# One pass for both places of a routed row, and combining, turning of weights and queries in one block

## The chip, the cores and the metric

The kernel runs on one core of a Trainium2 chip. The metric is the time of one execution on the device in microseconds (us). Three runs of the kernel before took 2514.4, 2520.49 and 2521.43 us; their median is 2520.49 us. The core has a tensor engine (PE, with its weight loads as PEld), a vector engine (DVE), a scalar engine (ACT), GpSimd (POOL) and a sync engine (SP), which here only issues DMAs. Each engine runs its own list of instructions in order, and they wait for each other through semaphores.

## The reference, cut to what matters

Four sequences of 512 tokens (T = 2048, in 16 tiles of 128 rows) of width 512 pass through two layers. A layer is a gated cross attention to a context and a gated mixture of experts:

```
x = x + g_xattn[0] * xattn0(norm(x), ctx)
x = x + g_ffn[0]   * moe0(norm(x))      # 64 experts, 8 for each token, inner width 192
x = x + g_xattn[1] * xattn1(norm(x), ctx)   # 32 heads of 16, axial rotary positions
x = x + g_ffn[1]   * moe1(norm(x))      # 8 experts, 2 for each token, inner width 512, biases
moe: for each token  sum over its chosen experts e of  weight(e) * expert_e(norm(x))
xattn1: q = rotate(norm(x) @ Wq),  k, v = split(ctx @ Wkv),  softmax attention,  @ Wout
```

A row goes to several experts. The kernel copies it into each chosen expert's region in memory (a place for each choice), runs the experts over blocks of 128 rows of one expert, and writes the results block after block; later each token fetches its results from there (a second place for each choice) and adds them with their weights.

## The kernel before, in words

The stages run one after the other, each in a block of its own that ends on all engines before the next one starts. In us of the profiled span they are: set-up to 36, attention of layer 0 to 176, router of layer 0 to 284, scatter of its rows beside the keys and values of layer 1 to 477, the 64 experts to 873, combining their results beside the turning of layer 1's expert weights to 1070, queries to 1190, attention of layer 1 to 1780, its output to 1857, router of layer 1 to 1935, its scatter to 1985, the 8 experts to 2462, and combining to 2527.

*Router* (`route`, L370). For each tile of 128 tokens DVE finds the best experts, and writes for each choice a row of ones and zeros over the experts (`hot`, L557), whose sum over choices gives the counts. PE turns these into the rank of every token within each expert (`bank_r`). After that, DVE runs `place_choices` (L654) over the 16 tiles in pairs: it builds `hot` again from the expert's number (L663), multiplies it by the table of places (L669) and sums over the experts (L674). Then come the counts, block tables and pads (L606 to L646). The place of a row in its expert's region is region start plus rank; its place among the results is the expert's first block times 128, plus rank. The latter table is made at L622, and its own run of `place_choices` is the function `place_results` (L702), which in layer 0 is the last DVE work of the next block.

*Scatter* (L713 on, the indirect DMA at L724). POOL issues one indirect DMA for each tile and choice, 128 in layer 0, from the places of the first run. In the same block SP and ACT clear the pads (`finish_route`), and PE, DVE, ACT and SP make keys and values of layer 1, whose rotary part is the class `RotaryParts` (L1171 on), used again for the queries: `product` on PE (L1200), `rotate` on DVE (L1226 to L1236), `turn` on PE (L1209), `split` on DVE and ACT (L1244 to L1261), and SP stores the three parts (L1267).

*First combine* (`combine_wide`, L1037). POOL fetches 8 rows' worth of results for each tile (L1058) into four buffers. DVE multiplies and adds them (L1076, L1079), adds the sum to the residual (L1083) and takes its moments (L1085 to L1089). DVE's loop waits through a helper, `hold` (L72), in which the value is in a register. Beside it `turn_narrow_weights` (L1842): SP loads 3 MB of one expert's weights, PE turns them 128 by 128 (L1895), ACT copies them out of PSUM (L1909), SP stores them; two experts are in flight, and nothing in that work needs the combine.

*Queries* (`queries`, L1352). SP loads Wq, POOL scales it (L1379), DVE makes the norm's scales of all 16 tiles and normalises the first batch of four tiles (L1415). PE turns each tile (L1392) and multiplies it with Wq; DVE rotates and splits; the four batches run in a loop.

## Time and profile before

| | us |
|---|---|
| median of three runs | 2520.49 |
| profiled execution | 2528.94 |
| its span, first to last instruction | 2527.2 |
| PE busy | 1739.2 (69%) |
| DVE busy | 1443.0 (57%) |
| ACT busy | 797.5 (32%) |
| POOL busy | 567.8 (22%) |

The profile is of one execution. Its granted TensorE clock is 0.839 of full speed in the mean. Busy shares are means over the stages named above, which have different limits, so the rows that follow are taken stage by stage. An entry such as `x2` says that a row stands for that many instructions; what stands in brackets is the idle time of the engine just before, and what ended it.

### The profile page before, as it was taken

The numbers are of one execution on the slowest core, as the hardware profiler recorded it, in microseconds if no ns is written. First come the engines' busy times: TensorE is split into PE (matmuls) and PEld (weight loads), VectorE is DVE, ScalarE is ACT, GpSimd is POOL, SyncE is SP. The second block draws the span as 40 slices with busy tenths as digits, with TensorE's granted clock in tenths as the row PEclk, the third lists the DMA queues.
The fourth block names the chain that finished last, engine by engine and source line by source line (L and its number), as shares of the span: only waits on it lengthen the run. The fifth ranks groups of instructions, "written<-read, shape, count | busy, mean of one in ns | idle before, by whom it ended". The sixth has DMA issues, their size and how long they took to land. (4 is left out here: it accounts for less than half of the span.)

```text
span 2527.2 us, 39585 instructions
## 1 busy us (share of the span) xinstructions
PE 1739.2 (69%) x7810; PEld 894.5 (35%) x7811; DVE 1443.0 (57%) x3293; ACT 797.5 (32%) x1673; POOL 567.8 (22%) x752
## 2 busy tenths in 40 slices
PE   2876047388888643165499898989681299999990
PEld 1436013255555443132023232323261144444440
DVE  3438425777777667654568777878354033333335
ACT  2321013277777632221055555555010011111100
POOL 0021377433230177500001111111013300000005
PEclk9985568699999966688589999999765599999995
DMA  3022366399996499813656666663202723241106
GB/s 104 0 41 39 125 234 245 103 255 247 247 241 168 154 392 398 339 45 73 83 69 86 84 85 84 85 85 53 77 17 104 314 69 112 108 170 50 45 26 199
DMA packets 230073, 344.63 MB, mean 136 GB/s; under 512 B 32732, under 2 KB 169500, under 8 KB 225820
## 3 DMA queue, kind: packets, MB, share of 16 engines
q1 hardware_dynamic: 145980, 189.81, 29.6%
q0 software_dynamic: 51200, 123.77, 18.4%
q10 hardware_dynamic: 32832, 30.42, 3.6%
q14 instruction: 46, 0.38, 0.0%
q8 instruction: 15, 0.25, 0.0%
HBM read 251.30 MB, written 126.22 MB: 149 GB/s over the span
## 5 line engine op out<-in xcount | busy, mean ns | idle before, releaser
L1707 DVE TENSOR_REDUCE xa_top<-xa_bank_u 128x1 f32<-128x512 f32 x568 | 368.0, 687 | 134.1 <-PE xa_bank_u L1567 124.1
L1683 ACT ACTIVATE xa_p<-xa_bank_s 128x1024 f32<-128x1024 f32 x264 | 258.8, 1022 | 303.4 <-PE xa_bank_s L1587 303.4
L1567 PE MATMUL xa_bank_u<-xa_ks,xa_qs 96*128 96x512 bf16 x568 | 230.7, 424 | 80.1 <-DMA xa_ks<-xa_of_head_wide 45.1
L2027 PE MATMUL ex_bank_h<-ex_w,ex_xT 128*128 x640 | 284.0, 597 | 0.0
L724 POOL DMA_INDIRECT mix_sorted<-rows,kept_mix_place x160 | 176.0, 1100 | 143.5 <-POOLq L373 56.8
L890 PE MATMUL ex_bank_gu<-wide_gate_up,ex_xT 128*128 x768 | 158.9, 330 | 46.0 <-issue 30.6
L1556 POOL DMA_DIRECT2D attendedT<-xa_attended x128 | 62.5, 488 | 519.6 <-DVE xa_attended L1743 510.0
L2106 DVE TENSOR_TENSOR ex_glu<-ex_bank_h,ex_bias 128x512 f32<-128x512 f32 x40 | 27.7, 692 | 255.4 <-PE ex_bank_h L2027 255.4
L1587 PE MATMUL xa_bank_s<-xa_qs,xa_ks 120*128 120x512 bf16 x528 | 170.8, 413 | 1.1 <-ACT xa_p L1683 1.1
L1058 POOL DMA_INDIRECT cb_got<-mix_results,kept_mix_result_place x128 | 138.3, 1080 | 142.1 <-POOLq L787 103.4
L2027 PEld LDWEIGHTS ex_bank_h<-ex_w,ex_xT 128*128 128x128 f32 x640 | 119.6, 192 | 135.6 <-issue 135.6
L1567 PEld LDWEIGHTS xa_bank_u<-xa_ks,xa_qs 96*128 96x128 bf16 x568 | 52.6, 100 | 280.3 <-DVE xa_top L1707 205.9
L2042 PE MATMUL ex_bank_y<-ex_w,ex_innerT 128*128 x320 | 143.9, 592 | 0.8 <-ACT ex_innerT L2081 0.8
L938 ACT ACTIVATE ex_gu<-ex_bank_gu 128x384 bf16<-128x384 f32 x192 | 94.3, 491 | 136.5 <-PE ex_bank_gu L890 129.5
L1599 PE MATMUL xa_bank_o<-xa_p,xa_vs 128*32 128x512 f32 x1024 | 136.6, 606 | 0.0
L1008 DVE CAST ex_ys<-ex_bank_y 128x512 bf16<-128x512 f32 x192 | 131.3, 684 | 5.5 <-DMA mix_results<-ex_ys 4.9
L1895 PE MATMUL tw_bank<-kept_ident,tw_raw 128*128 128x128 f32 x384 | 60.9, 337 | 102.5 <-DMA tw_raw<-in_L_ffn_w_dram 102.5
L2076 ACT ACTIVATE ex_gate<-ex_glu 128x512 f32<-128x512 f32 x40 | 25.2, 630 | 330.1 <-DVE ex_glu L2106 330.1
L905 PE MATMUL ex_bank_y<-wide_down,ex_innerT 96*128 x384 | 115.7, 383 | 16.5 <-ACT ex_innerT L958 14.3
L882 PE MATMUL ex_bank_x<-kept_ident_b,ex_xs 128*128 128x128 bf16 x768 | 76.3, 222 | 47.8 <-DMA ex_xs<-mix_sorted 47.6
L890 PEld LDWEIGHTS ex_bank_gu<-wide_gate_up,ex_xT 128*128 128x128 bf16 x768 | 73.8, 96 | 79.0 <-issue 54.4
L1895 PEld LDWEIGHTS tw_bank<-kept_ident,tw_raw 128*128 128x128 f32 x384 | 59.1, 180 | 104.5 <-issue 104.5
(259 smaller groups left out, 2895.8 us busy)
## 6 DMA issues: line engine op xcount, KB each, us to landing
ex_xs<-mix_sorted SPq DMA_DIRECT2D x192, 128.0 KB, 5.7
mix_results<-ex_ys ACTq DMA_DIRECT2D x192, 128.0 KB, 5.6
tw_raw<-in_L_ffn_w_dram SPq DMA_DIRECT2D x10, 2048.0 KB, 26.5
w1T<-tw_w1T SPq DMA_DIRECT2D x8, 2048.0 KB, 16.6
ex_w<-w1T POOLq DMA_DIRECT2D x8, 2048.0 KB, 9.0
xa_qs<-query_parts SPq DMA_DIRECT2D x108, 128.0 KB, 5.1
xa_ks<-key_parts SPq DMA_DIRECT2D x108, 128.0 KB, 8.6
wide_gate_up<-in_L_ffn_gate_proj_dram POOLq DMA_DIRECT2D x64, 192.0 KB, 5.3
```

Source lines behind the costliest of these rows:

```text
L724: nc.gpsimd.indirect_dma_start(out=mix.sorted, out_offset=bass.IndirectOffsetOnAxis(ap=mix.place[:, t * K + c:t * K + c + 1], axis=0), in_ ...
L890: mm = nc.tensor.matmul(bank_gu[n % 2][:, 0:W], xT[n % U][:, c * P:(c + 1) * P], w[:, :, c, :], start=(c == 0), stop=(c == HC - 1))
L1008: nc.vector.tensor_copy(ys[n][:, :], bank_y[n % 2][:, :]).then_inc(y_ready[n % 2], 1)
L1058: nc.gpsimd.indirect_dma_start(out=got[t % RING][:, c * H:(c + 1) * H], out_offset=None, in_=k.mix0.results, in_offset=bass.IndirectOffset ...
L1567: nc.tensor.matmul(bank_u[u % 2][:, :], qs[0:PART_ROWS, at + j * P:at + (j + 1) * P], ks[0:PART_ROWS, at:at + S], start=True, stop=True).t ...
L1587: mm = nc.tensor.matmul(bank_s[n][:, c * S:(c + 1) * S], ks[:, tile:tile + P], qs[:, at:at + S], start=True, stop=True)
L1599: mm = nc.tensor.matmul(bank_o[half][j * VW:(j + 1) * VW, :], vs[:, at:at + VW], p[half * QUAD + j][:, c * S:(c + 1) * S], start=(c == 0), ...
L1683: nc.scalar.activation(p[half * QUAD + j][:, n * 2 * S:(n + 1) * 2 * S], bank_s[n][:, :], ACT.Exp).then_inc(exp_ready, 1)
L1707: nc.vector.tensor_reduce(top[:, j * HG + h:j * HG + h + 1], bank_u[u % 2][:, :], AX_X, ALU.max).then_inc(unit_used, 1)
L1895: mm = nc.tensor.transpose(bank[(n * G + g) % BANKS][:, c * P:(c + 1) * P], raw[n][:, g * H + c * P:g * H + (c + 1) * P], k.ident[:, :])
L2027: mm = nc.tensor.matmul(bank_h[n % 2][:, half * I1:(half + 1) * I1], xT[n % 2][:, c * P:(c + 1) * P], w1[:, ds(slot * UP + c * W + half * ...
L2042: mm = nc.tensor.matmul(bank_y[:, :], innerT[:, c * P:(c + 1) * P], w2[:, ds(slot * DN + c * H, H)], start=(c == 0), stop=(c == HC - 1))
```

## The change

**Router.** `hot` of all 16 tiles is kept (in bf16). The counts and tables now come straight behind the weights. The table of results holds, for each token and expert, the expert's first block times 2048 plus the rank. One pass over the tiles multiplies the kept `hot` by it and sums (L650, L656 of the kernel after); five operations on all choices at once then split the number into both places (L659 to L666). `place_choices` and `place_results` are gone, in both layers, and the router's memory except zeros and pads is given back at its end.

**One block.** `combine_and_query` takes the place of `combine_wide`, `turn_narrow_weights` and `queries`. Its lists are written out without loops, with constants in nearly all waits. DVE combines the four tiles of the first batch, and then for each batch makes its scales, normalises, and combines one tile of the next batch between the steps of the rotation. PE turns weights in units of 1 MB (three for each expert, 24 in all), six units ahead of the first batch and six within each of the first three. SP loads a unit's successor (three units on) as soon as it is turned, and stores it when ACT has copied it. Wq is loaded and scaled at the start of the block, ahead of POOL's first fetch.

**Layout.** The turned weights lie as units of 128 by 2048, and the experts of layer 1 read the first matrix as two of them.

The order on DVE before, in the combine: the end of a tile (names with cb are of the combine; REGISTER_ALU and ISA are the register and wait instructions between).

```order
L1079 ISA
L1079 SCALAR_TENSOR_TENSOR cb_mixed<-cb_got,kept_mix_weights,cb_total 128x512
L74 ISA
L1083 ISA
L1083 SCALAR_TENSOR_TENSOR kept_xres<-cb_mixed,kept_gates,kept_xres 128x512
L1085 BN_STATS cb_stats<-kept_xres 128x6
L74 REGISTER_ALU
L1087 BN_AGGR cb_fresh_moments<-cb_stats 128x2
L74 REGISTER_ALU
L1089 ISA
L1089 COPY kept_moments<-cb_fresh_moments 128x2
L74 ISA
```

And after (cq is the new block; rp the rotation within it):

```order
L1329 TENSOR_SCALAR cq_total<-cq_got,kept_mix_weights 128x512
L1334 SCALAR_TENSOR_TENSOR cq_total<-cq_got,kept_mix_weights,cq_total 128x512 x6
L1334 SCALAR_TENSOR_TENSOR cq_mixed<-cq_got,kept_mix_weights,cq_total 128x512
L1338 SCALAR_TENSOR_TENSOR kept_xres<-cq_mixed,kept_gates,kept_xres 128x512
L1341 BN_STATS cq_stats<-kept_xres 128x6
L1344 BN_AGGR cq_moments<-cq_stats 128x2
L1155 TENSOR_TENSOR cq_rp_by_cos<-cq_rp_bank,kept_cos_of 128x512
L1160 TENSOR_TENSOR cq_rp_by_sin<-cq_rp_bank,kept_sin_of 128x256 x2
L1165 TENSOR_TENSOR cq_rp_rotated<-cq_rp_by_cos,cq_rp_by_sin 128x512
```

The register and wait instructions between the operations of a tile are gone from the list, and a tile of the next batch stands ahead of the rotation of this one.

The order on PE before, in the loop of the queries (q_bank_n turns a tile, q_rp_bank is the product with Wq, q_rp_bank_t turns the rotated tiles):

```order
L1392 MATMUL q_bank_n<-kept_ident,q_normed 128x128 x4
L1400 REGISTER_ALU
L1198 ISA
L1200 MATMUL q_rp_bank<-q_wq,q_normedT 128x512 x4
L1400 REGISTER_ALU
L1198 ISA
L1200 MATMUL q_rp_bank<-q_wq,q_normedT 128x512 x4
L1204 ISA
L1209 MATMUL q_rp_bank_t<-kept_ident,q_rp_rotated 128x128 x16
```

And after (cq_bank_w turns a unit of weights, 16 transposes each):

```order
L1289 MATMUL cq_bank_w<-kept_ident,cq_raw 128x128 x96
L1298 MATMUL cq_bank_n<-kept_ident,cq_normed 128x128 x8
L1129 MATMUL cq_rp_bank<-cq_wq,cq_normedT 128x512 x4
L1289 MATMUL cq_bank_w<-kept_ident,cq_raw 128x128 x16
L1298 MATMUL cq_bank_n<-kept_ident,cq_normed 128x128 x4
L1129 MATMUL cq_rp_bank<-cq_wq,cq_normedT 128x512 x4
L1289 MATMUL cq_bank_w<-kept_ident,cq_raw 128x128 x16
L1298 MATMUL cq_bank_n<-kept_ident,cq_normed 128x128 x4
L1129 MATMUL cq_rp_bank<-cq_wq,cq_normedT 128x512 x4
L1289 MATMUL cq_bank_w<-kept_ident,cq_raw 128x128 x16
L1129 MATMUL cq_rp_bank<-cq_wq,cq_normedT 128x512 x4
L1289 MATMUL cq_bank_w<-kept_ident,cq_raw 128x128 x16
L1138 MATMUL cq_rp_bank_t<-kept_ident,cq_rp_rotated 128x128 x16
L1289 MATMUL cq_bank_w<-kept_ident,cq_raw 128x128 x32
```

A weight unit stands now behind each product of a batch, and two more behind the turning of the rotated tiles.

The order on DVE before, in the router: the end of the first run over the choices and what follows.

```order
L674 TENSOR_REDUCE rt_place_f<-rt_hot 128x8
L74 REGISTER_ALU
L674 REGISTER_ALU
L674 TENSOR_REDUCE rt_place_f<-rt_hot 128x8
L659 REGISTER_ALU
L659 COMPARE_AND_BRANCH
L676 TENSOR_SCALAR kept_mix_place<-rt_place_f 128x128
L606 COPY rt_count<-rt_bank_c 64x1
L607 TENSOR_TENSOR rt_pad_at<-rt_bank_d,rt_region_at 1x64
```

And after, the end of the one pass and what follows:

```order
L656 TENSOR_REDUCE rt_packed<-rt_picked 128x8
L656 ISA
L656 TENSOR_REDUCE rt_packed<-rt_picked 128x8
L646 REGISTER_ALU
L646 COMPARE_AND_BRANCH
L659 CAST rt_packed_i<-rt_packed 128x128
L661 TENSOR_SCALAR rt_rank_i<-rt_packed_i 128x128
L662 TENSOR_SCALAR rt_packed<-rt_packed 128x128
L664 SCALAR_TENSOR_TENSOR kept_mix_place<-rt_expert_at,rt_rank_i 128x128
L666 SCALAR_TENSOR_TENSOR kept_mix_result_place<-rt_rank_i,rt_packed 128x128
```

The counts stood behind the pass and stand now ahead of it; behind it both places come out of one sum.

```diff
+RANKS = 2048
...
+        hot = sb("hot", [P, NT * K * E], BF16)
...
-            nc.vector.tensor_tensor(place[:, :].rearrange("p (t e) -> p t e", e=E),
-                                    bank_r[:, 0:NT * E].rearrange("p (t e) -> p t e", e=E),
-                                    region_at[:, :].unsqueeze(1).to_broadcast([P, NT, E]), ALU.add).then_inc(place_step, 1)
...
-            place_choices(nc, k, dve, mix, routed, place, mix.place, choice_step, place_ready, held)
...
+            nc.vector.tensor_scalar(first_block[:, :], bank_l[1][:, 0:E], float(RANKS), None, ALU.mult).then_inc(place_step, 1)
+            dve.wait_ge(rank_made, 1)
+            dve.wait_ge(place_step, 1)
+            nc.vector.tensor_tensor(block_and_rank[:, :].rearrange("p (t e) -> p t e", e=E),
                                     bank_r[:, 0:NT * E].rearrange("p (t e) -> p t e", e=E),
-                                    result_region_at[:, :].unsqueeze(1).to_broadcast([P, NT, E]), ALU.add).then_inc(result_step, 1)
+                                    first_block[:, :].unsqueeze(1).to_broadcast([P, NT, E]), ALU.add).then_inc(place_step, 1)
...
+            dve.wait_ge(place_step, 2)
+            dve.sem_inc(picked_out, 2)
+            with dve.Fori(0, NT // 2) as m:
+                for n in range(2):
+                    t = 2 * m + n
+                    dve.wait_ge(picked_out, t + 1)
+                    nc.vector.tensor_tensor(choice_view(picked[n][:, :]), choice_view(hot[:, ds(t * K * E, K * E)]),
+                                            block_and_rank[:, ds(t * E, E)].unsqueeze(1).to_broadcast([P, K, E]),
+                                            ALU.mult).then_inc(picked_in, 1)
+                for n in range(2):
+                    t = 2 * m + n
+                    hold(dve, picked_in, t + 1, held)
+                    nc.vector.tensor_reduce(packed[:, ds(t * K, K)], choice_view(picked[n][:, :]), AX_X, ALU.add).then_inc(picked_out, 1)
+            dve.wait_ge(picked_out, NT + 2)
+            nc.vector.tensor_copy(packed_i[:, :], packed[:, :]).then_inc(choice_step, 1)
+            dve.wait_ge(choice_step, 1)
+            nc.vector.tensor_scalar(rank_i[:, :], packed_i[:, :], RANKS - 1, None, ALU.bitwise_and).then_inc(choice_step, 1)
+            nc.vector.tensor_scalar(packed[:, :], packed[:, :], float(BLK) / RANKS, None, ALU.mult).then_inc(choice_step, 1)
+            dve.wait_ge(choice_step, 3)
+            nc.vector.scalar_tensor_tensor(mix.place[:, :], expert_at[:, :], float(mix.region), rank_i[:, :],
+                                           ALU.mult, ALU.add).then_inc(choice_step, 1)
+            nc.vector.scalar_tensor_tensor(mix.result_place[:, :], rank_i[:, :], 1.0 - float(BLK) / RANKS, packed[:, :],
+                                           ALU.mult, ALU.add).then_inc(choice_step, 1)
...
-def place_results(nc, k, mix, tag, routed, stack, block):
...
-            pe.wait_ge(self.left_ready, b * HC + g + 1)
+            pe.wait_ge(self.left_ready, b * HC + g + 1 + HC - self.turn_banks)
...
+    def rotate(self, nc, k, dve, b, tiles=range(TB)):
+        for j in tiles:
...
+def combine_and_query(nc, k):
...
+        raw = [sb(f"raw{n}", [P, HC * H], F32) for n in range(UNITS3)]
+        turned_w = [sb(f"turned_w{n}", [P, HC * H], F32) for n in range(UNITS3)]
+        bank_w = [ps(f"bank_w{n}", [P, H]) for n in range(2)]
...
+        @block.gpsimd
+        def _(pool):
+            pool.wait_ge(w_loaded, 16)
+            nc.gpsimd.tensor_scalar(wq[:, :], wq[:, :], float(D1) ** -0.5, None, ALU.mult).then_inc(w_scaled, 1)
+            for t in range(NT):
+                if t >= RING:
+                    hold(pool, mix_added, t - RING + 1, held_p)
+                for c in range(K0):
+                    nc.gpsimd.indirect_dma_start(
+                        out=got[t % RING][:, c * H:(c + 1) * H], out_offset=None, in_=k.mix0.results,
+                        in_offset=bass.IndirectOffsetOnAxis(ap=k.mix0.result_place[:, t * K0 + c:t * K0 + c + 1], axis=0)
+                    ).then_inc(got_rows[t % RING], 16)
...
+        @block.sync
+        def _(sp):
+            raws = (k.L1_w1, 0), (k.L1_w1, 1), (k.L1_w2, 0)
...
+            for u in range(E1 * UNITS3):
+                e, n = u // UNITS3, u % UNITS3
+                if e + 1 < E1:
+                    sp.wait_ge(w_turned, (u + 1) * HC)
+                    load(e + 1, n)
+                store(e, n)
+                if u >= UNITS and (u + 1) % UNITS == 0:
+                    rot.sync(sp, (u + 1) // UNITS - 2)
+            rot.sync(sp, NB - 1)
+            for n in range(UNITS3):
+                sp.wait_ge(w_stored[n], E1 * 16)
...
+        @block.tensor
+        def _(pe):
+            def turn_weights(u):
+                if u >= E1 * UNITS3:
+                    return
+                e, n = u // UNITS3, u % UNITS3
+                pe.wait_ge(raw_loaded[n], (e + 1) * 16)
+                for c in range(HC):
+                    done = (e * UNITS3 + n) * HC + c
+                    need(pe, w_kept, done - 1)
+                    for g in range(HC):
+                        mm = nc.tensor.transpose(bank_w[c % 2][:, g * P:(g + 1) * P],
+                                                 raw[n][:, g * H + c * P:g * H + (c + 1) * P], k.ident[:, :])
+                    mm.then_inc(w_turned, 1)
...
+            pe.sem_inc(normedT_made, TB)
+            rot.start_tensor(pe)
+            for u in range(UNITS):
+                turn_weights(u)
+            pe.wait_ge(w_scaled, 1)
+            for b in range(NB):
+                turn(b, 0)
+                for j in range(TB):
+                    pe.wait_ge(normedT_kept, b * TB + j + 2)
+                    if j + 1 < TB:
+                        turn(b, j + 1)
+                    rot.product(nc, pe, b, j, lambda c: normedT[j % 2][:, c * P:(c + 1) * P],
+                                lambda c: wq[:, c * H:(c + 1) * H], HC)
+                    turn_weights((b + 1) * UNITS + j)
+                rot.turn(nc, k, pe, b)
+                for u in range(TB, UNITS):
+                    turn_weights((b + 1) * UNITS + u)
...
+        @block.vector
+        def _(dve):
+            def combine(t):
+                n = t % TB
+                hold(dve, got_rows[n], (t // RING + 1) * 16 * K0, held)
+                for c in range(K0):
...
+                        dve.wait_ge(sum_step, t * K0 + c)
+                        if c == K0 - 1:
+                            need(dve, mix_added, t)
+                        nc.vector.scalar_tensor_tensor(mixed[:, :] if c == K0 - 1 else total[:, :], row, w, total[:, :],
+                                                       ALU.mult, ALU.add).then_inc(sum_step, 1)
...
+            def scales(b):
...
+            def normalise(b):
...
+            rot.start_vector(dve)
+            for j in range(TB):
+                combine(j)
+            for b in range(NB):
+                scales(b)
+                normalise(b)
+                if b + 1 < NB:
+                    combine((b + 1) * TB)
+                rot.rotate(nc, k, dve, b, range(2))
+                if b + 1 < NB:
+                    combine((b + 1) * TB + 1)
+                rot.rotate(nc, k, dve, b, range(2, TB))
+                if b + 1 < NB:
+                    combine((b + 1) * TB + 2)
+                rot.split(nc, dve, b)
+                if b + 1 < NB:
+                    combine((b + 1) * TB + 3)
...
+        @block.scalar
...
+            def keep_weights(u):
+                if u >= E1 * UNITS3:
+                    return
+                e, n = u // UNITS3, u % UNITS3
+                need(act, w_stored[n], e * 16)
+                for c in range(HC):
+                    act.wait_ge(w_turned, u * HC + c + 1)
+                    nc.scalar.activation(turned_w[n][:, c * H:(c + 1) * H], bank_w[c % 2][:, :], ACT.Copy).then_inc(w_kept, 1)
...
-                for to, of in ((w1[:, n * UP:(n + 1) * UP], k.w1T[ds(e, 1)].rearrange("a p n -> (a p) n")),
-                               (w2[:, n * DN:(n + 1) * DN], k.w2T[ds(e, 1)].rearrange("a p n -> (a p) n")),
+                for to, of in ((w1[:, n * UP:(n + 1) * UP].rearrange("p (u n) -> p u n", u=2),
+                                k.wT[ds(e, 1), 0:2].rearrange("a u p n -> (a p) u n")),
...
-                    place_results(nc, k, k.mix0, "pr0", routed, stage, block)
...
-        with ExitStack() as stage, nc.Block() as block:
-            combine_wide(nc, k, stage, block)
-            turn_narrow_weights(nc, k, stage, block)
+        combine_and_query(nc, k)
         clear_spent(nc)
-        queries(nc, k)
```

## Rows read from the trace of the kernel before

**Rows 1.** Busy time by stage: stretch, length, PE PEld DVE ACT POOL, PEclk, DMA share, GB/s.
```profile
284.00:477.00 193.00, 73.31 (x192) 34.56 (x192) 83.70 (x149) 31.24 (x56) 144.81 (x128) 0.68 0.61 212
873.00:1070.00 197.00, 60.95 (x384) 59.08 (x384) 121.54 (x193) 50.68 (x97) 138.28 (x128) 0.64 0.98 373
1058.10:1068.30 10.20, 0.00 (x0) 0.00 (x0) 7.54 (x12) 0.00 (x0) 0.00 (x0) 0.50 0.44 163
1070.00:1190.00 120.00, 80.44 (x256) 41.47 (x256) 61.11 (x117) 28.34 (x51) 5.39 (x1) 0.84 0.18 61
```

**Rows 2.** DVE in the first router: start us, duration us, line, what.
```profile
246.82 1.29 DVE L663 TENSOR_TENSOR rt_hot<-kept_iota,rt_expert_at 128x512 f32<-128x512 f32 x2 [0.43 <-DVEq L658]
275.96 0.15 DVE L606 COPY rt_count<-rt_bank_c 64x1 f32<-64x1 f32 x1
282.76 0.33 DVE L646 TENSOR_TENSOR kept_mix_rows_at<-rt_unused,rt_bank_d 1x192 int32<-1x192 f32 x1
```

**Rows 3.** Groups by line and shape: busy us, mean ns, idle before.
```profile
L674 DVE TENSOR_REDUCE rt_place_f<-rt_hot 128x512 f32 x32 | 20.3, 676 | 0.0
L563 DVE TENSOR_REDUCE rt_chosen<-rt_hot 128x512 f32 x14 | 13.6, 1017 | 0.0
L1079 DVE SCALAR_TENSOR_TENSOR cb_total<-cb_got,kept_mix_weights,cb_total 128x512 f32<-128x512 bf16 x96 | 72.1, 751 | 22.1 <-DVE cb_total L1079 18.4 <-DVE cb_total L1076 3.7
L1895 PE MATMUL tw_bank<-kept_ident,tw_raw 128*128 128x128 f32 x384 | 60.9, 337 | 102.5 <-DMA tw_raw<-in_L_ffn_w_dram 102.5
```

**Rows 4.** POOL, DVE and SP at the end of the scatter, in order.
```profile
439.95 0.97 POOL L724 DMA_INDIRECT mix_sorted<-rows,kept_mix_place  x1 [0.30 <-issue]
446.22 3.28 POOL L724 DMA_INDIRECT mix_sorted<-rows,kept_mix_place  x1 [0.30 <-issue]
447.37 1.29 DVE L669 TENSOR_TENSOR rt_hot<-rt_hot,rt_result_place 128x512 f32<-128x512 f32 x2
467.78 3.28 POOL L724 DMA_INDIRECT mix_sorted<-rows,kept_mix_place  x1 [0.31 <-issue]
477.56 2.39 SPq L836 DMA_DIRECT2D ex_xs<-mix_sorted  x4
```

**Rows 5.** POOL at the start of the first combine.
```profile
874.78 1.02 POOL L1058 DMA_INDIRECT cb_got<-mix_results,kept_mix_result_place  x1 [103.39 <-POOLq L787]
894.36 1.38 POOL L1058 DMA_INDIRECT cb_got<-mix_results,kept_mix_result_place  x1 [0.30 <-issue]
```

**Rows 6.** First and last DVE rows of the first combine.
```profile
890.48 0.49 DVE L1076 TENSOR_SCALAR cb_total<-cb_got,kept_mix_weights 128x512 f32<-128x512 bf16 x1 [18.69 <-DMA cb_got<-mix_results,kept_mix_result_place]
...
1068.04 0.17 DVE L1089 COPY kept_moments<-cb_fresh_moments 128x2 f32 x1 [0.24 <-DVE cb_fresh_moments L1087]
```

**Rows 7.** DVE and POOL in the last combine's first tile.
```profile
2469.01 0.75 DVE L2184 SCALAR_TENSOR_TENSOR cb_total<-cb_got,kept_mix_weights,cb_total 128x512 f32<-128x512 f32 x1
2469.13 0.67 POOL L2162 COPY cb_at_tile<-kept_mix_result_place 128x2 int32<-128x2 int32 x1
2469.80 0.75 DVE L2189 SCALAR_TENSOR_TENSOR cb_final<-cb_total,kept_gates,kept_xres 128x512 f32<-128x512 f32 x1
```

**Rows 8.** The query stage, from its weights to the next stage's start.
```profile
1074.38 5.39 POOL L1379 TENSOR_SCALAR q_wq<-q_wq_raw 128x2048 f32<-128x2048 f32 x1 [22.62 <-DMA q_wq_raw<-in_L_xattn_Wq_dram]
1079.89 1.92 DVE L1415 TENSOR_SCALAR q_normed<-kept_xres,kept_moments,kept_rstd 128x512 f32<-128x512 f32 x4 [8.01 <-PEq L1384]
1091.95 7.03 PE L1200 MATMUL q_rp_bank<-q_wq,q_normedT 128*128 128x512 f32 x16
...
1185.23 1.47 DVE L1249 TENSOR_TENSOR q_rp_part<-q_rp_left,q_rp_part 128x512 bf16<-128x512 f32 x2
1191.13 2.73 SPq L1510 DMA_DIRECT2D xa_qs<-query_parts  x6
```

**Rows 9.** DMA issues of the page: KB each, median us to landing.
```profile
tw_raw<-in_L_ffn_w_dram SPq DMA_DIRECT2D x10, 2048.0 KB, 26.5
```

**Rows 10.** DVE in the second router.
```profile
1916.22 0.40 DVE L663 TENSOR_TENSOR rt_hot<-kept_iota,rt_expert_at 128x16 f32<-128x16 f32 x2 [0.43 <-DVEq L658]
```

More of the change, by code:

```diff
@@ L373, in route @@
     with ExitStack() as stack:
-        sb, _, sem = stage_memory(nc, kept, tag)
-        _, ps, _ = stage_memory(nc, stack, tag)
+        kept_sb, _, sem = stage_memory(nc, kept, tag)
+        zeros = kept_sb("zeros", [P, H], mix.rows_type)
+        pad_at = kept_sb("pad_at", [1, mix.experts], I32)
+        sb, ps, _ = stage_memory(nc, stack, tag)
         E, K, R = mix.experts, mix.chosen, mix.rows_type
@@ L386, in route @@
         best_at = [sb(f"best_at{n}", [P, 8], U32) for n in range(2)]
-        hot = [sb(f"hot{n}", [P, K * E], F32) for n in range(2)]
+        hot = sb("hot", [P, NT * K * E], BF16)
+        picked = [sb(f"picked{n}", [P, K * E], F32) for n in range(2)]
         all_best = sb("all_best", [P, NT * K], F32)
@@ L556, in choose @@
                     dve.wait_ge(best_step, first * 4 + 6 + 2 * n)
-                    nc.vector.tensor_tensor(choice_view(hot[n][:, :]), k.iota[:, 0:E].unsqueeze(1).to_broadcast([P, K, E]),
+                    nc.vector.tensor_tensor(choice_view(hot[:, ds(t * K * E, K * E)]), k.iota[:, 0:E].unsqueeze(1).to_broadcast([P, K, E]),
                                             expert_at[:, ds(t * K, K)].unsqueeze(2).to_broadcast([P, K, E]),
@@ L1216, in start_vector @@
         dve.sem_inc(self.part_ready[2], HC)
-    def rotate(self, nc, k, dve, b):
-        for j in range(TB):
+    def rotate(self, nc, k, dve, b, tiles=range(TB)):
+        for j in tiles:
             n, i = j % 2, b * TB + j
@@ L1243, in split @@
                 dve.wait_ge(self.part_ready[2], b * HC + g + 1)
-                nc.vector.tensor_tensor(self.left[g][:, :], self.bank_t[g][:, :], self.parts[0][:, g * S:(g + 1) * S],
+                nc.vector.tensor_tensor(self.left[g][:, :], self.bank_t[g % self.turn_banks][:, :], self.parts[0][:, g * S:(g + 1) * S],
                                         ALU.subtract).then_inc(self.left_ready, 1)
@@ L2027, in up @@
                         mm = nc.tensor.matmul(bank_h[n % 2][:, half * I1:(half + 1) * I1], xT[n % 2][:, c * P:(c + 1) * P],
-                                              w1[:, ds(slot * UP + c * W + half * I1, I1)], start=(c == 0), stop=(c == HC - 1))
+                                              w1[:, ds(slot * UP + (half * HC + c) * I1, I1)], start=(c == 0), stop=(c == HC - 1))
                 mm.then_inc(h_made, 1)
@@ L2262, in flamingo_layers @@
                 finish_route(nc, k, k.mix1, "fr1", routed, stage, block)
-                place_results(nc, k, k.mix1, "pr1", routed, stage, block)
                 scatter_rows(nc, k, k.mix1, "sc1", stage, block)
```

357 lines of the change are left out of this document (119 added, 238 removed).

## The prediction

> **What bounds the kernel now.** I read the busy time by stage first, then the rows of each touched stage in order of time. The stages stand behind each other, so a stage is worth the way from its first row to the next stage's first. In the scatter's stage [rows 1] POOL is busy for 144.8 of 193 us and no other engine for half; its last rows and SP's first load of the next stage [rows 4] show that POOL ends it. In the combine's stage [rows 1] no engine is above 70%, but the DMA engines stand at 0.98 and 373 GB/s: they carry POOL's fetched rows and 50 MB of weights read and written. The query stage [rows 1] is the reverse: DMA 0.18, PE 80 and DVE 61 of 120 us. The routers run on DVE alone over the choices [rows 2].
>
> **First router, -9.7 us.** Before, the pass over the choices lasts from 246.82 to 275.96 us, 29.1 us or 3.6 for each of eight pairs of tiles, in three parts of about 1.2: build, multiply, sum [rows 2]. The counts follow, from 275.96 to 283.09, 7.1 us. After, the counts begin about where the first addition of places stood, 245.4 (estimate, 1.4 ahead of the pass), and end at 252.6. The pass without its first part takes 8 x 2.4 = 19.2, its start 0.4 and the five unpacking operations 1.2 (estimates from the small rows of that chain): 273.4, against 283.1. Two things no row shows. The product of a bf16 by an f32 operand: the nearest is the 751 ns of the multiply-add over bf16 rows [rows 3] against 0.64 a tile here, so 16 x 0.1 = +1.6 at worst and, if bf16 were read at twice the pace, -5. The strided sum that reads `hot`: 1017 ns against 676 for the same elements read in order [rows 3]; it stays strided, so it can give at most 16 x 0.34 = -5.4 if bf16 eases it. I take 0 for both: the rows that read bf16 show no gain.
>
> **Scatter, -16.8 us.** The fetches of POOL take 0.97 us and follow at 1.28; while DVE runs the second pass over the choices, seven take 3.28 and follow at 3.59 [rows 4]. Two two-input passes back to back (build and multiply) hold them until the sum begins: the fetch of 446.22 ends at 449.50, 0.84 behind the multiply that ends at 448.66. With that pass gone the seven cost 7 x (3.59 - 1.28) = 16.2 less, and the two ahead of them 0.6. The last ends at 454.2 instead of 471.06. What is late next: the keys' last store, begun where DVE's second pass began at about 443, and landed before 450 by the 6.5 us from the last fetch's end to the next stage's first load (estimate), so POOL still ends the stage. The Trainium skill's page "SBUF — State Buffer", section "Who interferes with whom", speaks against this term: it has an exclusive port pair for instructions with two SBUF inputs, but infers that a tensor_tensor leaves descriptor generation alone. By that the term would be nothing and the sum 16.8 smaller; the 3.28 here says otherwise, and I go by it.
>
> **Combine, weights and queries in one block, -48.3 us.** Before, from 874.08 (where POOL's block opens, 0.7 ahead of its first fetch [rows 5]) to 1191.13 [rows 8]: 317 us.
> Start: Wq's load and POOL's scaling now stand ahead of the first fetch: 5.39 [rows 8] and a load of about 4.8, so +10.2, first fetch at 885.0.
> First batch: the first tile's rows were there 15.7 us after the first fetch (890.48 - 874.78) [rows 5, 6]; tiles followed every (1068.2 - 10.1 - 890.5)/15 = 11.2 us, as fetches take 0.96 or, started inside a multiply-add, 1.38, plus 0.30. So the fourth tile is there at 885.0 + 15.7 + 33.6 = 934.3. A tile was 10.1 us on DVE with 7.54 busy [rows 1], since each multiply-add waited 0.23 (22.1/96) on a register [rows 3]. Where the wait is a constant the gap is 0.04: 2469.80 - 2469.01 - 0.75 [rows 7]. Without the copy of moments and with ten such gaps a tile is 7.8. First batch combined: 942.1.
> Batches: a query batch has (61.1 - 1.1)/4 = 15.0 of DVE busy [rows 1], with gaps 15.9 (estimate); scales 2.0 (six small operations at the 0.35 of the counts' chain); four tiles of the next batch 31.2. DVE waits for PE between the first two rotated tiles: a product is 3.5 (7.03/2) [rows 8], a unit of weights 60.9/24 = 2.5 [rows 3], turning a tile 0.6 (estimate): 6.6 for each tile against a rotation of 2.1, so 4.5, and 1.6 more ahead of the fourth: 6.1. Together 55.2, three times: 165.6.
> Last batch: 2.0 + 28.6 (the mean of the four, (1186.7 - 1079.9)/4 = 26.7 [rows 8], with its own normalising), and 4.4 to the next stage as now. End: 942.1 + 165.6 + 30.6 + 4.4 = 1142.7, against 1191.1.
> What hides the rest: 32 fetches are 40 to 54 us in a batch of 55, just hidden. The bytes (25 read, 25 written for weights, 17 of rows, 6 of query parts) are 74 MB in 269 us, 275 GB/s against 373 reached. If DVE's gaps stayed at 0.23, +20.
>
> **Second router, -3.3 us.** Eight pairs lose a part of 0.40 and its gap, 8 x 0.45 = 3.6 [rows 10], and the addition's 0.3; unpacking takes back 0.6 (both estimates). There the second pass ran beside undisturbed fetches and hid; nothing for it. The experts' new layout has the same bytes: 0.
>
> **Sum.** -9.7 - 16.8 - 48.3 - 3.3 = -78.1. The profiled execution took 2528.94 (span 2527.2 and 1.7 around it), 8.5 above the median 2520.49; so 2450.8 on its own clock, and 2442 beside the median.
>
> **Rivals.**
> 1. *The fused block is limited by weights or by PE's clock* (22%). Each unit needs its slot's reload, and three slots are in flight: 26.5 us to landing [rows 9] and 2.5 to turn give 58 for six units, 3 a batch over my 55; at 35 us landing, 75 a batch, +60. For it: today PE waits 102.5 us for those loads [rows 3]. Against: the stage then moves 373 GB/s, and units would ask for 275. Or PE stays at the lower level, as its mean in today's combine is 0.64 [rows 1]: products and units double, 6.1 us of waits become about 20, +42. Against: PE is busier than in the query stage (0.84). Time 2465 to 2500.
> 2. *DVE's denser combine locks POOL out* (6%): gaps of 0.04 may not let a fetch in, as in the scatter. Then about one fetch gets through in each chain of 7.8 us, a batch takes some 68 and the start 13 more: +51, 2493. Against: POOL's copy of 2469.13 lies inside a multiply-add, and ends at 2469.80, before the next has begun [rows 7]; one 0.04 gap was enough.
> 3. *Slower than before* (4%): the round trip of a weight unit decides. SP is one queue, in which a reload stands behind the stores and behind the landing of the query parts; ACT's copies wait for a store of the slot to land, and PE's products wait behind a unit that has not come. From 41 us for a round trip (three batches at 82 or more) the whole gain is lost; at 48, 96 a batch, +122: 2564. Against: loads of 3 MB land in 26.5 today in a full queue.
> 4. *The change doesn't overlap* (4%): the block takes 317 again and the rest 30 is eaten by one of the above: 2515 to 2527.
> 5. *More than forecast* (6%): DVE never waits for PE (-18), bf16 eases the router (-5): 2419 and below.
> 6. *The scatter's slow fetches have another cause than DVE's second pass* (3%): then 2442 + 16.8 = 2459. For it: they are also the last of their stage. Against: the 0.84 above, and all seven at one length.
>
> **How the numbers follow.** The forecast as worked out (2420 to 2465) has 55%, rivals 1 to 6 have 22, 6, 4, 4, 6 and 3%. The likeliest gives 2442. From 2414 to 2495 about 85% lie: the low end takes rival 5, the high end rivals 1 and 2; what is left out is 3 and 4 and the tails. A measurement of this kernel can tell about 0.3% (7.5 us) from no change; faster by more than that 0.92, within it 0.04, slower 0.04.
>
> **What would show it.** Right: no fetch of the scatter above 1.6 us and the stage's end 26 us earlier than now; multiply-adds of the combine 0.79 apart; batches of the new block 55 apart and the next stage's first load 268 us after its opening; PE's idle time ended by DVE's normalising or by ACT, hardly by weight loads. Wrong: PE idle before units for weight loads (rival 1 or 3), products of 7 us at a granted clock of 0.5, or fetches of several us beside DVE's chains (rival 2).

## The result, and the profile after

The kernel after takes 2427.34 us (median of four runs, 2421.51 to 2432.2), the kernel before 2517.44 us (four runs). The ratio is 0.9641, with a 95% interval of 0.9612 to 0.9669: 90 us less, where 78 were forecast (2442 us). The profiled execution took 2421.51 us, its span 2420.0.

Stage by stage, from one first row to the next, the two profiled executions compare so:

| stage | before | after | change | forecast |
|---|---|---|---|---|
| router of layer 0, to its last DVE row | 108.5 | 99.0 | -9.5 | -9.7 |
| scatter, to the first load of the 64 experts | 194.5 | 175.5 | -19.0 | -16.8 |
| the 64 experts | 396.5 | 393.2 | -3.3 | 0 |
| combine, weights and queries | 317.1 | 255.4 | -61.7 | -48.3 |
| attention of layer 1 | 595.6 | 585.3 | -10.3 | 0 |
| router of layer 1 | 78.0 | 75.4 | -2.6 | -3.3 |

The touched stages give -92.8. The 64 experts and the attention are unchanged code. Over all profiles of this document they take 393.2 to 397.0 and 579.1 to 595.8 us, so their -3.3 and -10.3 are no effect of the change; the medians, which differ by 90, hardly contain them.

Rows of DVE after, in the router (start, duration, line): the one pass, and the last of the unpacking, which answer to [rows 2].

```profile
254.29 1.29 DVE L650 TENSOR_TENSOR rt_picked<-rt_hot,rt_block_and_rank 128x512 f32 x2
255.50 1.27 DVE L656 TENSOR_REDUCE rt_packed<-rt_picked 128x512 f32 x2
...
274.41 0.28 DVE L666 SCALAR_TENSOR_TENSOR kept_mix_result_place<-rt_rank_i,rt_packed 128x128 int32<-128x128 int32 x1
```

A multiply of the bf16 `hot` by f32 takes as long as one of two f32, 1.29 for two, and the strided sum that reads `hot` takes 1015 ns, against 1017 [rows 3]. So of the bounds put on these two unknowns (+1.6, -5 and -5.4) none came into play.

The end of the scatter after (POOL's last fetch, which is one of its indirect DMAs, and SP's first load of the next stage), which answers to [rows 4]:

```profile
442.73 0.96 POOL L707 DMA_INDIRECT mix_sorted<-rows,kept_mix_place  x1 [0.31 <-issue]
450.15 1.74 SPq L819 DMA_DIRECT2D ex_xs<-mix_sorted  x3
```

No fetch of that stage is above 1.6 us now, and the next stage begins 6.5 us behind the end of the last, as before.

The new block by stretches (length; busy PE, PEld, DVE, ACT, POOL; granted clock; DMA share; GB/s): the whole, its first batch, the three batches that overlap, and the last. They answer to [rows 1].

```profile
843.35:1098.73 255.38, 147.70 (x640) 96.65 (x640) 181.38 (x312) 82.73 (x150) 144.97 (x129) 0.74 0.80 292
843.35:910.40 67.05, 19.96 (x96) 15.76 (x96) 29.50 (x44) 14.86 (x25) 49.05 (x42) 0.55 0.89 329
910.40:1063.10 152.70, 106.90 (x480) 70.13 (x480) 135.69 (x236) 59.65 (x111) 95.92 (x87) 0.81 0.87 319
1063.10:1098.73 35.63, 20.84 (x64) 10.75 (x64) 16.18 (x34) 8.23 (x14) 0.00 (x0) 0.81 0.32 109
```

DVE is as busy as before, 181 us against 183 in the two old stages together; what went is idle time, which was 134 us in their 317 and is 74 in the 255 now. In the middle stretch DVE is busy for 135.7 of 152.7 us: it sets the pace. What it waits for in the whole block, by group (busy us, mean ns, then idle time ahead and what ended it):

```profile
L1334 DVE SCALAR_TENSOR_TENSOR cq_total<-cq_got,kept_mix_weights,cq_total 128x512 f32<-128x512 bf16 x96 | 72.2, 752 | 3.4
L1155 DVE TENSOR_TENSOR cq_rp_by_cos<-cq_rp_bank,kept_cos_of 128x512 f32<-128x512 f32 x16 | 10.9, 684 | 21.0 <-PE cq_rp_bank L1129 20.9
L1329 DVE TENSOR_SCALAR cq_total<-cq_got,kept_mix_weights 128x512 f32<-128x512 bf16 x16 | 7.7, 481 | 38.4 <-DMA cq_got<-mix_results,kept_mix_result_place 38.4
```

The idle time between multiply-adds is 3.4/96 = 0.04 us, where it was 0.23 [rows 3]. The 38.4 us for fetched rows lie in the first batch alone. Of the 21.0 us for products 11.7 lie in the last batch, where DVE has no tile to combine between the rotations, so 9.3 in the three that overlap. A batch begins with the first row of its scales; here it is for batches 0, 1 and 3, with the one wait of size in batch 0:

```profile
910.45 0.17 DVE L1348 TENSOR_SCALAR cq_veps<-cq_moments 128x4 f32<-128x4 f32 x1
...
926.52 0.69 DVE L1155 TENSOR_TENSOR cq_rp_by_cos<-cq_rp_bank,kept_cos_of 128x512 f32<-128x512 f32 x1 [2.84 <-PE cq_rp_bank L1129]
...
961.12 0.17 DVE L1348 TENSOR_SCALAR cq_veps<-cq_moments 128x4 f32<-128x4 f32 x1
...
1063.10 0.17 DVE L1348 TENSOR_SCALAR cq_veps<-cq_moments 128x4 f32<-128x4 f32 x1
```

A batch is (1063.10 - 910.45)/3 = 50.9 us. The page's DMA issues have the weight units (KB each, median us to landing), which answer to [rows 9]:

```profile
cq_raw<-in_L_ffn_w_dram SPq DMA_DIRECT2D x24, 1024.0 KB, 12.3
wT<-cq_turned_w SPq DMA_DIRECT2D x24, 1024.0 KB, 13.8
```

### The profile page after: what moved, and what is told of

It reads as the page before. It is cut to its first block and busy times, and to the rows that moved or that the text cites. A ratio compares the mean times of both kernels' runs of the same rounds, so it can differ in the third digit from the quotient of the medians.

```text
span 2420.0 us, 38178 instructions
## 1 busy us (share of the span) xinstructions
PE 1736.0 (72%) x7810; PEld 889.4 (37%) x7811; DVE 1395.3 (58%) x3171; ACT 800.4 (33%) x1676; POOL 551.2 (23%) x752
## 5 line engine op out<-in xcount | busy, mean ns | idle before, releaser
L707 POOL DMA_INDIRECT mix_sorted<-rows,kept_mix_place x160 | 157.1, 982 | 130.1 <-issue 51.1
L2094 DVE TENSOR_TENSOR ex_glu<-ex_bank_h,ex_bias 128x512 f32<-128x512 f32 x40 | 27.7, 692 | 256.2 <-PE ex_bank_h L2015 256.2
L2015 PEld LDWEIGHTS ex_bank_h<-ex_w,ex_xT 128*128 128x128 f32 x640 | 119.6, 192 | 135.7 <-issue 135.7
L1646 PE MATMUL xa_bank_s<-xa_qs,xa_ks 120*128 120x512 bf16 x528 | 163.8, 398 | 2.1 <-ACT xa_p L1742 2.0
L1243 POOL DMA_INDIRECT cq_got<-mix_results,kept_mix_result_place x128 | 139.6, 1091 | 38.9 <-issue 38.9
L1129 PE MATMUL kv_rp_bank<-kv_wkv,kv_ctx_tile 128*128 128x512 f32 x64 | 37.7, 719 | 101.0 <-ACT kv_ctx_tile L1490 101.0
L974 DVE COPY ex_xT<-ex_bank_x 128x512 bf16<-128x512 bf16 x192 | 80.6, 420 | 18.5 <-PE ex_bank_x L865 18.4
## 6 DMA issues: line engine op xcount, KB each, us to landing
cq_raw<-in_L_ffn_w_dram SPq DMA_DIRECT2D x24, 1024.0 KB, 12.3
```

The source lines that it names most:

```text
L707: nc.gpsimd.indirect_dma_start(out=mix.sorted, out_offset=bass.IndirectOffsetOnAxis(ap=mix.place[:, t * K + c:t * K + c + 1], axis=0), in_ ...
L1243: nc.gpsimd.indirect_dma_start(out=got[t % RING][:, c * H:(c + 1) * H], out_offset=None, in_=k.mix0.results, in_offset=bass.IndirectOffset ...
L1646: mm = nc.tensor.matmul(bank_s[n][:, c * S:(c + 1) * S], ks[:, tile:tile + P], qs[:, at:at + S], start=True, stop=True)
L2015: mm = nc.tensor.matmul(bank_h[n % 2][:, half * I1:(half + 1) * I1], xT[n % 2][:, c * P:(c + 1) * P], w1[:, ds(slot * UP + (half * HC + c) ...
```

## The experiments

**The one pass alone.** The kernel after, with `combine_and_query` taken back (cut to the lines of its caller; the old functions and the old layout of the weights come back with them):

```diff
-        combine_and_query(nc, k)
+        with ExitStack() as stage, nc.Block() as block:
+            combine_wide(nc, k, stage, block)
+            turn_narrow_weights(nc, k, stage, block)
+        clear_spent(nc)
+        queries(nc, k)
```

> The one pass for both places alone; combining, turning of weights and queries stay as before. Theory (the two halves add up, and the scatter's slow fetches come from DVE's second pass): the router 9.5 us shorter, the scatter's stage 19, the second router 2.6, so -31 us, a ratio of 0.988, and no fetch of the scatter above 1.6 us. Rival (the fetches are slow at the end of the scatter for another reason): they stay at 3.3 us and the change is -12 us, 0.995. On the attention of layer 1, which is not touched and was 595.6 us in the profile of before and 585.3 in that of after: if that difference is between executions, it can come out anywhere from 585 to 596 here; if it is handed down by the new block, 596.

Measured: 2491.62 us, ratio 0.9912 (0.9877 to 0.9946), which is 22 us less (the medians differ by 25). In its profile router and scatter together are 275.2 us, against 302.9 before and 274.5 after, and no fetch is slow. The stages came out as in the theory. The ratio alone says less: the interval just holds the theory's 0.988 and just leaves out the rival's 0.995. The attention was 595.8.

**The block alone.** The kernel before, with `combine_and_query` for the three (the same lines the other way round).

> The fused block alone; the router and the second pass beside the scatter stay as before. Theory: the block is 255 us instead of 317, so -62 us, a ratio of 0.9755, and with the -31 of the other half the whole 0.964. Rival (the halves interact, as the block takes over a state of clock or of queues from the stages ahead): a ratio above 0.98 or below 0.97. Attention of layer 1: 585 us if the block hands the difference down, else 585 to 596.

Measured: 2461.16 us, ratio 0.9784 (0.9744 to 0.9823). The block is 255.9 us long, as in the kernel after. The two halves' product, 0.9912 x 0.9784 = 0.970, and the whole, 0.964, lie within their intervals' reach; the stages add up (-27.7 and -61.2). The attention was 595.7 behind the new block, so that block doesn't hand a shorter one down.

This run also shows what ended the scatter's stage. The second pass is still there, from DVE's row at 440.36 on. The fetches happened to be ahead, and only the last two were held; others beside the same pass were not:

```profile
440.36 1.29 DVE L663 TENSOR_TENSOR rt_hot<-kept_iota,rt_expert_at 128x512 f32<-128x512 f32 x2
441.57 0.96 POOL L724 DMA_INDIRECT mix_sorted<-rows,kept_mix_place  x1 [0.30 <-issue]
445.83 1.50 POOL L724 DMA_INDIRECT mix_sorted<-rows,kept_mix_place  x1 [0.30 <-issue]
447.63 3.29 POOL L724 DMA_INDIRECT mix_sorted<-rows,kept_mix_place  x1 [0.30 <-issue]
451.22 3.29 POOL L724 DMA_INDIRECT mix_sorted<-rows,kept_mix_place  x1 [0.30 <-issue]
469.27 0.23 DVE L676 TENSOR_SCALAR kept_mix_result_place<-rt_place_f 128x128 int32<-128x128 f32 x1
473.31 1.74 SPq L836 DMA_DIRECT2D ex_xs<-mix_sorted  x3
```

POOL is done at 454.51, and the next stage begins at 473.31, 3.8 us behind the end of DVE's last row. So here DVE's pass, behind the keys, ended the stage. Router and scatter are 300.9 us, only 2 less than before with its seven slow fetches. In the kernel before the two were nearly a tie: the last fetch ended at 471.06 and the stage 6.5 us later, at 477.56 [rows 4], while DVE's pass, which ended at 471.67, would by the same 3.8 us have ended it at about 475.5. The held fetches cost some 2 us of the 19. The run with constant waits, below, agrees: five fetches held, POOL done at 464.92, and the next stage again 3.8 us behind the end of DVE's pass.

**Constant waits alone.** The kernel before, with its combine written out:

```diff
-        with dve.Fori(0, NT // RING) as i:
+        for i in range(NT // RING):
...
-                        hold(dve, sum_step, t * K0 + c, held)
+                        dve.wait_ge(sum_step, t * K0 + c)
```

> The kernel before, with one edit: its combine is written out with constant waits, so that a tile takes DVE 7.8 us and not 10.1; queries and weights stay in stages of their own. Theory (that stage is bound by POOL's fetches and the DMA engines, tiles come every 11.2 us, so DVE's waits were hidden there, and the whole gain of the block is from overlap): only the last tile is shorter, -2 to -3 us, a ratio of 0.999. Rival (the register waits set the pace of the combine): 16 x 2.3 = -37 us, 0.985.

Measured: 2517.89 us, ratio 0.9996 (0.9969 to 1.0022). DVE's groups in it:

```profile
L1079 DVE SCALAR_TENSOR_TENSOR cb_total<-cb_got,kept_mix_weights,cb_total 128x512 f32<-128x512 bf16 x96 | 72.2, 752 | 3.4
L1076 DVE TENSOR_SCALAR cb_total<-cb_got,kept_mix_weights 128x512 f32<-128x512 bf16 x16 | 8.3, 518 | 65.5 <-DMA cb_got<-mix_results,kept_mix_result_place 65.5
```

The gaps went from 22.1 to 3.4 us, and the wait for fetched rows took their place (32.2 before, 65.5 here). The two old stages together took 314.2 us instead of 317.1, as the theory has it. So denser waits are worth next to nothing where the fetches set the pace. What they are worth in the new block, where DVE sets it, no run shows by itself; the forecast put 20 us. The attention of this run was 584.7 behind the old stages: it varies between executions whatever stands ahead. Over all profiles here it lies between 579.1 and 595.8, and the granted clock goes with it (the kernel before, and a run of the kernel after with additions on DVE; columns as above):

```profile
1191.10:1786.70 595.60, 488.26 (x2444) 157.86 (x2444) 431.86 (x784) 276.24 (x296) 63.17 (x132) 0.88 0.57 78
```

```profile
1097.60:1676.60 579.00, 472.01 (x2444) 152.06 (x2444) 429.70 (x784) 275.05 (x296) 62.78 (x132) 0.90 0.58 80
```

PE's busy time differs by as much (488 and 472 us, at 0.88 and 0.90), DVE's by 2 us and ACT's by 1. Why the clock differs, no run shows.

**What holds a fetch: five runs that leave it open.** In each, 12 instructions of DVE stand behind the keys in the kernel after, beside the last fetches; their results are not used. First, additions of two SBUF tiles:

```diff
+        for i in range(12):
+            if i >= 4:
+                dve.wait_ge(aside_step, i - 3)
+            nc.vector.tensor_tensor(aside[i % 4][:, :], k.xres[:, 0:H], k.xres[:, H:2 * H], ALU.add).then_inc(aside_step, 1)
```

> The kernel after, with 12 additions of two SBUF tiles (128x512 f32) put back to back on DVE behind the keys, beside the last fetches of the scatter; their results are not used. Theory (a DVE instruction with two SBUF inputs holds off the fetch until it ends, and back to back they leave no gap): one fetch waits for nearly all of the 12 x 0.6 = 7.3 us, a row of 7 to 8 us, and POOL's last fetch ends some 6.5 us later than in the kernel after (450 instead of 443.7 us). Rival (a tensor_tensor leaves the fetches alone): all fetches stay at 0.96 to 1.5 us.

Measured, POOL and DVE in order (ten of the twelve lie in the window):

```profile
430.06 6.28 DVE L1487 TENSOR_TENSOR kv_aside<-kept_xres 128x512 f32<-128x512 f32 x10
431.28 1.50 POOL L707 DMA_INDIRECT mix_sorted<-rows,kept_mix_place  x1 [0.30 <-issue]
433.08 0.96 POOL L707 DMA_INDIRECT mix_sorted<-rows,kept_mix_place  x1 [0.30 <-issue]
```

One fetch takes 1.50, the others 0.96 among the same additions. The theory's fetch of 7 to 8 us did not come: a fetch does not wait for a whole row of such additions. The same place with sums over one input:

> The kernel after, with 12 sums over one SBUF tile (128x512 f32, one input) put back to back on DVE behind the keys, beside the last fetches of the scatter; their results are not used. Theory (only two SBUF inputs hold off a fetch): fetches stay at 0.96 to 1.0 us beside them and POOL's last one ends at 443.7 us as in the kernel after. Rival (any busy DVE holds them off): a row of 7 to 8 us.

Measured: 0.96 beside them (1.34 for one that began in the keys' last operation). Then the two properties that the second pass has and the additions lack, a result written over an input (`aside = aside * x`), and inputs that repeat elements (`is_equal` of a row of 64 and of eight numbers):

> The kernel after, with 12 multiplies on DVE behind the keys, beside the last fetches of the scatter, each of which writes over one of its two SBUF inputs as the multiply of the second pass did; their results are not used. The additions into a third tile held no fetch for more than 1.5 us. Theory 1 (writing over an input makes the hold): a fetch of 3 us or more among them. Theory 2 (operands that repeat elements, as in the second pass, make it): all fetches stay below 1.6 us.

> The kernel after, with 12 comparisons on DVE behind the keys, beside the last fetches of the scatter, whose two SBUF inputs repeat elements (a row of 64 eight times, and eight numbers 64 times each) as the build of the second pass did; their results are not used. Theory 2 (operands that repeat elements hold the fetch): one fetch of 3 us or more among them. Theory 1 (writing over an input does): all fetches stay below 1.6 us.

Measured: at most 1.13 us among the multiplies and 0.96 among the comparisons (1.34 for one that began ahead of them); neither theory's 3 us came. Last, the first run's additions without waits and signals:

> The kernel after, with 12 additions of two SBUF tiles on DVE behind the keys, as in the first run of this kind, but without a wait or a signal between them; their results are not used. With waits they followed at 0.62 to 0.63 us and held no fetch for more than 1.5 us; the second pass of before followed at 0.60 and held seven for 3.3. Theory (what holds a fetch is that DVE's two-input instructions follow with no gap at all): they follow at 0.60 here and one fetch takes 6 to 8 us. Rival (it is something else in the second pass): all fetches stay below 1.6 us, and the cause stays open.

Measured: they follow at 0.62 as before, not at 0.60, and the longest fetch is again 1.50.

What in the second pass (a loop with pairs of builds, multiplies and sums) holds a fetch for 3.3 us stays open, and a rival is untested. The pass itself did not hold every fetch. Of those that began beside it, seven of nine in the kernel before, five of nine in the run with constant waits and two of six with the block alone took 3.28 or 3.29 us, the others 0.96 to 1.51. The first held one began 3.6, 7.3 and 7.3 us behind the start of the pass, and each held one 0.02 to 0.05 us behind the start of a pair of builds; yet one that began 0.03 behind such a start took 1.48. The twelve instructions last only 7.2 to 7.6 us. So it may be the moment at which a fetch begins, or a longer stretch of work on DVE, and not the kind of instruction; these five runs can't tell. For the time it matters little, as the block-alone run shows.

**What still waits in the block.** The weight units in another order on PE, and ACT's copies with them: none behind the first product, three behind the turning of the rotated tiles.

```diff
-                    turn_weights((b + 1) * UNITS + j)
+                    if j >= 1:
+                        turn_weights((b + 1) * UNITS + j - 1)
                 rot.turn(nc, k, pe, b)
-                for u in range(TB, UNITS):
+                for u in range(TB - 1, UNITS):
```

> The kernel after, with one edit of order on PE and ACT: of a batch's six weight units none stands behind the first product, one behind each of the other three, and three behind the turning of the rotated tiles. Theory (DVE sets the pace of a batch, and its only wait of size is the 2.8 to 3.2 us for the second tile's product, behind which a unit stands ahead): those waits go, three batches of 48 instead of 50.9, -9 us, a ratio to before of 0.9605. Rival (the units' loads and stores set the pace): the wait moves to the units and the batch stays at 51, 0.964.

Measured: 2421.6 us, ratio 0.9632 (0.9576 to 0.9687); the block is 253.4 us, 2 less instead of 9. DVE's waits for products fell from 21.0 to 12.4 us, as expected, and the first two batches took 48.5 and 48.3 us. The third took 54.1, because a new wait came. DVE and ACT at the scales behind it:

```profile
1007.13 0.17 DVE L1349 TENSOR_SCALAR cq_veps<-cq_moments 128x4 f32<-128x4 f32 x1
1009.82 1.09 ACT L1400 ACTIVATE cq_turned_w<-cq_bank_w 128x512 f32<-128x512 f32 x2 [4.46 <-DMA wT<-cq_turned_w]
...
1013.20 0.18 DVE L1351 RECIPROCAL cq_rough<-cq_deviation 128x4 f32<-128x4 f32 x1 [5.90 <-ACT cq_deviation L1406]
```

ACT's square root, which the reciprocal waits for, stands behind the copies of the third unit, and these wait until the slot they write to has been stored. ACT works through its list in order, and so a store of weights held up the norm.

Wq not scaled by POOL; ACT's copy of the turned tile takes the factor:

```diff
-            nc.gpsimd.tensor_scalar(wq[:, :], wq[:, :], float(D1) ** -0.5, None, ALU.mult).then_inc(w_scaled, 1)
...
+                    nc.scalar.activation(normedT[j % 2][:, :], bank_n[:, :], ACT.Copy, scale=float(D1) ** -0.5).then_inc(normedT_kept, 1)
```

> The kernel after, with one edit: Wq is not scaled by POOL ahead of its first fetch; ACT multiplies by the same factor while it copies the turned tiles. Theory (the first batch is bound by the fetches, which start 10.7 us after the block's opening because of the load and the scaling): the first batch is combined 10 us earlier, -10 us, a ratio to before of 0.960. Rival (the first batch waits for the prologue of six weight units, which PE ended at about 892 in the kernel after, and the DMA engines are at 0.89 there): -3 us or less, 0.963.

Measured: 2418.25 us, ratio 0.9615 (0.9566 to 0.9664); the block is 245.5 us, 9.9 less, and the first batch is combined 56.7 us after the opening instead of 67.1. DVE's wait for fetched rows fell from 38.4 to 28.0 us. So the first batch is bound by the fetches, and the load and scaling of Wq ahead of them were paid in full. Both edits together:

> Both edits, of the units' order and of the scaling. Theory: they add up, -19 us to the kernel after, a ratio to before of 0.9565, about 2408 us. Rival (with DVE's waits gone POOL's fetches or the weights' loads become the bound): as the better of the two alone, 0.960.

Measured: 2408.47 us, ratio 0.9567 (0.9519 to 0.9615), the block 242.0: on the theory's number, though the root of one batch was again late (3.65 us). Two units behind the fourth product and two behind the turning, with the scaling on ACT:

> The kernel after, with the scaling moved to ACT's copy, and the six weight units of a batch placed otherwise: none behind the first product, one behind the second and third, two behind the fourth, two behind the turning of the rotated tiles as in the kernel after. In the run with three units behind the turning, DVE's waits for products fell from 21 to 12 us, but its norm scales of one batch took 7.1 us instead of 1.4, as ACT's square root stood behind the copies of those units. Theory: with two behind it ACT is free in time as in the kernel after, DVE's waits stay low, a batch takes 48 us and the block 237 us (255 less 10 less 8.5), a ratio to before of 0.956. Rival (the fourth product's two units delay the turning of the rotated tiles instead): a batch of 50 or more, the block 244 us or more, 0.960.

Measured: 2409.27 us, ratio 0.9557 (0.9531 to 0.9584). The first row of the scales of the first and of the last of its four batches:

```profile
900.41 0.17 DVE L1348 TENSOR_SCALAR cq_veps<-cq_moments 128x4 f32<-128x4 f32 x1
...
1047.77 0.17 DVE L1348 TENSOR_SCALAR cq_veps<-cq_moments 128x4 f32<-128x4 f32 x1
```

A batch is (1047.77 - 900.41)/3 = 49.1 us and the block 239.9, between theory and rival; the root comes in time in each batch. The interval lies below that of the kernel after (0.9612 to 0.9669): this version beats both kernels, the one after by 0.7% in medians (2409.27 against 2427.34). From the one with three units behind the turning it can't be told apart.

## Why the prediction was right, and where it was not

The direction and the order of the terms held; the sum was 12 us short by the medians, and two steps missed.

*First router.* The sum of 9.7 came out at 9.5. Counted from the stage's first row, the chain of counts began 0.6 us later than estimated, as it now waits for PE's counts, which stand behind the ranks on PE's list. Most of this was made good where 0.4 had been put for the start of the pass, which follows the chain at once.

*Scatter.* The size was near (16.8 against 19.0), but the step that the held fetches are the price missed most of the cause. POOL did end the stage in the profile of before, yet by 2 us only: with the fetches long done, the block-alone run still waits for the pass on DVE, behind the keys. The forecast weighed POOL's last fetch, which ended at 471.06 [rows 4], and not the end of DVE's last row at 471.67. Both went with the same edit, so the number came near by luck, as far as the mechanism goes. The step that two-input instructions hold a fetch until the sum begins fits the seven held ones, and not the two unheld ones (1.08 and 1.51) that began beside the same pass ahead of them. The rule weighed there (section "Who interferes with whom" of the Trainium skill's "SBUF — State Buffer", which infers that a tensor_tensor leaves descriptor generation alone) fits the four runs with plain tensor_tensor instructions, 0.96 to 1.50 us, and not the seven fetches of 3.28.

*The block.* Opening to fourth tile was 59.3 us against 60.2, the last batch 30.4 against 30.6. The term that was mis-sized is the batch, 55.2 against 50.9. DVE's waits for PE were put at 6.1 a batch, and 9.3/3 = 3.1 were measured. The sum let PE end the first product just when DVE was ready to rotate. The rows of batch 0 show that PE was ahead (the trace has 8 matmuls for one product):

```profile
915.29 5.00 PE L1129 MATMUL cq_rp_bank<-cq_wq,cq_normedT 128*128 128x512 f32 x8
921.56 0.67 DVE L1155 TENSOR_TENSOR cq_rp_by_cos<-cq_rp_bank,kept_cos_of 128x512 f32<-128x512 f32 x1
```

PE ended that product at about 920.3, 1.3 us before DVE began to rotate, and took 6.2, 6.2 and 5.8 us for the next three, where 6.6 was put. So the wait for the second was about 2.9 instead of 4.5, and for the fourth 0.15 at most instead of 1.6. The scales took 1.45 instead of 2.0, a tile 7.6 instead of 7.8, and small gaps the rest. Together 3 x 4.3 = 12.9 of the 13.4 by which the block came out shorter.

*The rivals.* Weights as the bound: units landed in 12.3 us. The forecast's 26.5 is the time of loads of 2 MB, neither of a unit's 1 MB nor of 3; loads of 1 MB took 29.4 in the old stage. The batches move 319 GB/s and the old stage 373; that the lower load makes landing shorter is argued, not shown by a run of its own. PE waited 16.8 us for units, all ahead of the first batch, and DVE none. The granted clock was 0.81 of full speed in the batches and a matmul of a product took 648 ns, close to the query stage before (0.84 and 668 ns). POOL locked out by dense chains: fetches took 0.94 to 1.42 us beside them, and DVE never waited for rows behind the first batch. Rivals 3, 4 and 6 did not come. Of the 18 us that rival 5 put on DVE's waits for PE about 9 came. That the constant waits do next to nothing by themselves was not in the forecast, and is the run that explains the gain best: the old combine was bound by fetches and transfers at 373 GB/s, the old queries by PE and DVE with the DMA engines at a share of 0.18, and the block lets one fill the other.

## What to carry to other kernels

Two stages with different bounds can gain in one block what tuning one of them does not give: here 61 us for the block alone, and 3 for denser waits in the old combine. Work out the new pace from the engine whose busy times add up highest, and when it waits for another engine, subtract the head start that the other has. What stands ahead of the first fetch of a stage bound by fetches is paid in full (10 us here). When a stage's end is put down to one engine's last row, look for the last rows of the others beside it. When one engine's list takes over work that waits for transfers, ask which short instruction of another chain stands behind it.

## What the runs showed of the hardware

The attention, some 590 us of unchanged code, differs by 17 us between executions, and its granted clock with it (0.88 to 0.90), so that a difference of profiles must be read by stages. Twelve two-input additions on DVE cost a fetch beside them at most 0.5 us (1.50 against 0.96). Beside a loop of builds, multiplies and sums two to seven fetches of an execution took 3.3 us, and others beside the same loop 0.96 to 1.51; the cause is open. In the combine, dependent multiply-adds on DVE stood 0.23 us apart in a loop with waits against a value in a register, and 0.04 written out with constants (22.1 and 3.4 us over 96).
